# A changed product layout, a copied-and-transposed receptance, and one Newton step fewer in a one-core RWKV + mixture-of-experts block

## The chip, the cores and the metric

The kernel runs on one core of one Trainium2 chip. The metric is the device time of one execution in microseconds (us). The kernel before ran at a median of 959.49 us over 2 runs (959.31 to 959.67); the execution that was profiled took 957.15 us.

The core has TensorE for matmuls and transposes (PE in the rows, its weight loads PEld), VectorE (DVE), ScalarE (ACT), GpSimd (POOL), and SyncE (SP), which here only issues transfers. Each works through its own list of instructions in order and meets the others at semaphores.

## What is computed

A residual block over x of shape (8, 1024, 128) in float32: first an RWKV-like attention with 16 heads of 8 channels, then a mixture of 8 experts (two per token) with one shared expert. Cut to the parts that matter here:

```python
r = (xr @ Wr.T)    # xr, xk, xv: x mixed with the row before it
k = (xk @ Wk.T)
v = (xv @ Wv.T)
def step(state, inp):               # one chunk of time
    rc, kc, vc = inp
    att = rc @ kc
    yc = att * Wmat @ vc + rc @ state * wb
    new_state = ws * state + kc * wk @ vc
    return (new_state, yc)
...
mean = y.mean(axis=-1, keepdims=True)      # over the 8 channels of a head
var = y.var(axis=-1, keepdims=True)
yn = (y - mean) / jnp.sqrt(var + EPS)      # the group norm
yn = yn * ln_w + ln_b
out = (yn * g) @ Wo.T
...
x = x + layernorm(attention(layernorm(x)))
x = x + layernorm(experts(layernorm(x)))
```

Wmat holds, per head, decay powers below the diagonal and a bonus on it.

## The kernel before

Tokens are worked on in 16 tiles of 512 (128 times by 4 batch rows). There are four stages, one behind the other: the attention (tiles 0 to 15), the router rounds (group norm, output projection, shared expert, choice of experts, scatter of rows), the expert stage over 71 blocks of 256 rows, and a final sum with a layer norm. The order on each engine is written out by hand as Python loops; nothing is planned by a program.

**Attention.** Within a chunk the product att * Wmat @ vc is not formed by way of att. GpSimd makes, for each pair of heads, the 8 by 8 outer products z = k[n] v[m] of each token (`a_z`, L482, 8 a tile, six buffers). TensorE multiplies each with the decay table of its head (`a_D`, three PSUM banks). VectorE multiplies the result by r[n] (`a_P`, L853, 8 a tile, each 512 elements a partition), and sums over n with one reduction for every two products (`a_y`, L861, 4 a tile, 1024 elements in, 128 out). In z, D and the product, m lies innermost and n outside it: the sum over n reads its eight terms at a step of eight floats.

Around it, for each tile t: VectorE takes the moments of tile t+2 (`a_stats`, L824 and L829); GpSimd makes its inverse deviation (`a_rstd`, L452 to L464) between the third and the fourth `a_z`; ScalarE normalises it (`a_xn`); TensorE transposes it into PSUM bank A (`a_xT`, L1299); ScalarE and VectorE split it into two half-precision parts (`a_xh` L604, `a_xl` L835). `a_proj` gives k, v and r of tile t+1, one quarter at a time, in two banks, and ScalarE copies them out (`a_kvr`, L635). `a_gT` gives the gate. From tile 2 on a state of the earlier chunks adds to the output: `a_rT` gives r transposed in bank A (six matmuls of 512 columns, from the projection's weights again), `a_rTd` (L845) decays it, `a_YI` multiplies it with the state in bank S, and `a_yi` (L886) adds that. `a_U` and `a_um` (L872) use bank S too, so `a_YI` waits for `a_um`.

The order on TensorE in a tile is: a_rT, D0, proj 0, D1, U, D2, proj 1, D3, YI, proj 2, D4, proj 3, D5, xT, D6, gT, D7. The order on VectorE is: stats, rTd, P0, P1, y0, um, P2, P3, y1, P4, P5, y2, S (L879), P6, xl, P7, y3, yi. I call the four reductions of a tile y0 to y3. The next tile's a_rT waits for this tile's `a_xl`, since both use bank A. All plain matmuls go through the helper at L1290.

**Router rounds.** Round i does the group norm of tile i, the residual and norm of tile i-1 and the routing of tile i-2. VectorE finds 1/sqrt of the group variance from an integer guess (`r_norm_guess`) and three Newton steps (`r_newton`, L1013, L1015, L1017, three instructions of 64 elements each), then scales y (`r_yn`, L1024), which TensorE transposes (L1428).

The copy out of the projection and the order of a tile's start on TensorE read:

```python
act.activation(kvr[t % 2]..., bkK[q % 2][:, 0:3 * C]..., ACT.Copy, scale=FC_DESCALE)   # a_kvr, L635
if t >= 2:
    a_rT(t)
a_D(t, 0)
if ahead_1:
    a_proj(t + 1, 0)
```

Of the kernel before, what the change touches and what calls it, by code (L numbers as in the profile page):

```python
# [8 lines left out]
ALU = mybir.AluOpType  # L9
ACT = mybir.ActivationFunctionType  # L10
# [56 lines left out]
def build(nc, x, maa_k, maa_v, maa_r, maa_g, decay, faaaa, wr, wk, wv, wg, wo, ln_w, ln_b,  # L67
          wfc_s, bfc_s, wproj_s, bproj_s, w_router, wfc, bfc, wproj, bproj, out):
    ctx = ExitStack()
    with ctx:  # L70
# [45 lines left out]

        WORK = 16100
        work = sb("work", [P, WORK])
        cut_at = [0]

        def cut(n, dt=F32, of=None):
# [20 lines left out]
        w128 = cut(1)  # L142
        hmask = cut(C)
        rTd = cut(TOK)
        kdec = cut(TOK)
# [82 lines left out]
            "a_stats a_mv a_ve a_rstd a_nm a_xc a_xn a_xT a_xh a_edge a_xl a_p a_kvr a_gT a_g "  # L228
            "a_rT a_rTd a_z a_D a_P a_y a_kdec a_U a_um a_S a_YI a_yi "
            "r_set r_const bp_in bp_hi bp_lo "  # L230
# [194 lines left out]
        def _(pool):  # L425
# [41 lines left out]
            def a_edge(t):  # L467

                pool.wait_ge(s["a_p"], Q * (t - 1))
                pool.wait_ge(s["a_gT"], t - 1)  # L470
                pool.wait_ge(s["a_xl"], t - 1)
                if t >= 4:
                    pool.wait_ge(s["a_rT"], t - 3)
                pool.tensor_copy(xT4[t % 2][:, :, :, 0], xT4[t % 2][:, :, :, P]).then_inc(s["a_edge"], 1)

            def a_z(t, hp):
                n = H // 2 * t + hp
                if hp == 0:
                    pool.wait_ge(s["a_kvr"], Q * (t + 1))
                if n >= ZB:  # L480
                    pool.wait_ge(s["a_D"], n - ZB + 1)
                pool.tensor_tensor(  # L482
                    z[n % ZB].rearrange("p (g n m) -> p g n m", n=N, m=N),
                    pair_of(of_head(t, KK), hp).rearrange("p (g n) -> p g n", n=N).unsqueeze(3).to_broadcast([P, 2 * Q, N, N]),
                    pair_of(of_head(t, VV), hp).rearrange("p (g m) -> p g m", m=N).unsqueeze(2).to_broadcast([P, 2 * Q, N, N]),
                    ALU.mult).then_inc(s["a_z"], 1)
# [115 lines left out]
        def _(act):  # L602
# [216 lines left out]
        def _(dve):  # L819
# [18 lines left out]
            def a_rTd(t):  # L838

                dve.wait_ge(s["a_rT"], t - 1)  # L840
                if t == 2:
                    dve.wait_ge(s["dtab_done"], H + 3)
                else:
                    dve.wait_ge(s["a_YI"], t - 2)
                dve.tensor_tensor(rTd.rearrange("p (q s) -> p q s", q=Q), bkA[:, :].rearrange("p (q s) -> p q s", q=Q),  # L845
                                  rtab.unsqueeze(1).to_broadcast([P, Q, P]), ALU.mult).then_inc(s["a_rTd"], 1)

            def a_P(t, hp):
                n = H // 2 * t + hp
                dve.wait_ge(s["a_D"], n + 1)  # L850
                if n >= 4:
                    dve.wait_ge(s["a_y"], (n - 4) // 2 + 1)
                dve.tensor_tensor(pp[n // 2 % 2][:, n % 2 * TOK:(n % 2 + 1) * TOK].rearrange("p (g m) -> p g m", m=N),  # L853
                                  bkD[n % ND][:, :].rearrange("p (g m) -> p g m", m=N),
                                  pair_of(of_head(t, RR), hp).unsqueeze(2).to_broadcast([P, 2 * Q * N, N]),
                                  ALU.mult).then_inc(s["a_P"], 1)

            def a_y(t, g):
                n = H // 4 * t + g
                dve.wait_ge(s["a_P"], 2 * n + 2)  # L860
                dve.tensor_reduce(tile_of(yres, t)[:, g * P:(g + 1) * P].rearrange("p (g m) -> p g m", m=N),  # L861
                                  pp[n % 2].rearrange("p (g n m) -> p g m n", n=N, m=N), AX.X, ALU.add)\
                   .then_inc(s["a_y"], 1)
# [51 lines left out]
            for n in range(4):  # L915
                dve.wait_ge(s["w_hi_done"], 2 * n + 2)
                for d in range(2):
# [10 lines left out]
                              ahead[:, :].unsqueeze(1).to_broadcast([P, H, P]), ALU.mult).then_inc(s["dtab_done"], 1)  # L928
            dve.tensor_scalar(rtab, rtab, FC_DESCALE, 0.0, ALU.mult, ALU.add).then_inc(s["dtab_done"], 1)
            dve.wait_ge(s["dtab_done"], 2)  # L930
# [79 lines left out]
            def r_newton(u, k):  # L1010
                n = R_N * u + 3 + 3 * k
                dve.wait_ge(s["r_n"], n)
                dve.tensor_tensor(gsq, grs, grs, ALU.mult).then_inc(s["r_n"], 1)  # L1013
                dve.wait_ge(s["r_n"], n + 1)
                dve.tensor_tensor(gtm, gsq, hvn, ALU.mult).then_inc(s["r_n"], 1)  # L1015
                dve.wait_ge(s["r_n"], n + 2)
                dve.scalar_tensor_tensor(out=grs, in0=gtm, scalar=1.5, in1=grs, op0=ALU.add, op1=ALU.mult)\  # L1017
                   .then_inc(s["r_n"], 1)
# [100 lines left out]
            for i in range(TILES + 2):  # L1119
# [168 lines left out]
        def _(pe):  # L1288
# [18 lines left out]
            def a_proj(t, q):  # L1307
# [314 lines left out]
```

## Time and profile before

| | us |
|---|---|
| median of 2 runs | 959.49 |
| the profiled execution | 957.15 |
| its span | 955.4 |
| attention, from its first decay matmul (29.3) to the last `a_yi` (315.2) | 285.9 |
| router rounds and the setting up of the expert stage (to about 598) | 283 |
| expert stage (to about 885) and final stage (to 955.4) | 357 |

| busy in the span | PE | DVE | ACT | POOL |
|---|---|---|---|---|
| us | 712.1 | 742.7 | 399.2 | 554.3 |
| share | 75% | 78% | 42% | 58% |

The shares are means over stages that have different limits, so they tell little by themselves. The profiled time is 1.75 us longer than its span: what lies around the program. Times in rows count from the start of the span. TensorE's matmuls are pipelined, so the durations of neighbours overlap; the distance between starts tells what one costs.

### The profile page before, as it was taken

To read this page: it belongs to the slowest core of one execution; us is meant where nothing else is said; L and a number is where in the kernel's file an instruction comes from. 1 tells how busy PE (TensorE), PEld (TensorE's weight loads), DVE (VectorE), ACT (ScalarE), POOL (GpSimd) and SP (SyncE) were. 2 spreads that over 40 slices of the span, in tenths; PEclk is the share of its full clock that TensorE was granted. 3 is DMA by queue.
4 is the path that set the end of the run, shared out by engine and by line. 5 is a ranking of instruction groups with operands and counts; after the bars stand their busy time and mean duration, and the time that the engine had idled before them with its cause. 6 is when DMAs were issued, how large, how long until landed. Compare 5 with 4: busy or idle time off the path is not lost.

```text
span 955.4 us, 19577 instructions
## 1 busy us (share of the span) xinstructions
PE 712.1 (75%) x5905; PEld 539.1 (56%) x5905; DVE 742.7 (78%) x1783; ACT 399.2 (42%) x938; POOL 554.3 (58%) x634
## 2 busy tenths in 40 slices
PE   3988889898988276777768671899999999999100
PEld 2656666566656155665657451677777777777100
DVE  4898998999899689888888873566666666666597
ACT  6333233223320156555564650444444444444154
POOL 2676566656663117777767786255555555555565
PEclk9999999999999578878798886899999999999655
DMA  7600000000000101111111112222222222221585
GB/s 210 180 1 1 1 0 2 1 1 1 1 1 1 39 24 46 57 46 59 59 47 59 46 60 89 71 69 68 65 72 68 63 67 74 65 69 43 160 234 150
DMA packets 73470, 56.62 MB, mean 59 GB/s; under 512 B 9742, under 2 KB 67898, under 8 KB 73372
## 3 DMA queue, kind: packets, MB, share of 16 engines
q1 hardware_dynamic: 64732, 37.53, 14.2%
q0 software_dynamic: 8640, 17.84, 5.8%
q8 instruction: 54, 0.88, 0.4%
q14 instruction: 44, 0.36, 0.1%
HBM read 27.13 MB, written 24.02 MB: 54 GB/s over the span
## 4 chain that ended last, share of the span: by engine, by line
PE 54%; DVE 22%; issue 11%; POOL 7%; ACT 3%; DMA 1%; SPq 1%; DVEq 0%; ACTq 0%; POOLq 0%
PE bank L1290 50%; DVE work L853 3%; POOL routed_rows L564 3%; DVE xres L1042 2%; PE bank L1428 2%; PE bank L1542 2%; DVE work L994 1%; POOL work L482 1%; DVE work L1015 1%; DVE work L1017 1%; DVE work L1024 1%; DVE work L1062 1%; ACT work L604 1%; DVE work L1074 1%; POOL gres L454 1%
## 5 line engine op out<-in xcount | busy, mean ns | idle before, releaser
L1290 PE MATMUL bank<-work 128*128 128x256 f32 (+10 forms) x1596 | 288.9, 328 | 74.0 <-issue 23.7
L1290 PEld LDWEIGHTS bank<-work 128*128 128x128 f16 (+1 forms) x1596 | 193.1, 142 | 173.3 <-issue 53.4
L585 POOL DMA_INDIRECT routed_out<-work,gres x142 | 158.7, 1117 | 137.8 <-DVE work L1237 115.7
L792 ACT ACTIVATE gres<-bank,pcol 128x256 f32<-128x256 f32 x284 | 111.5, 474 | 151.7 <-PE bank L1290 151.7
L482 POOL TENSOR_TENSOR work<-work 128x512 f32<-128x512 f32 x128 | 139.8, 1115 | 48.4 <-ACT work L635 46.9
L564 POOL DMA_INDIRECT routed_rows<-work x128 | 139.4, 1089 | 37.6 <-issue 36.9
L1290 PE MATMUL bank<-wexp,gres 128*128 x1704 | 133.0, 222 | 0.2
L861 DVE TENSOR_REDUCE yres<-work 128x128 f32<-128x1024 f32 x64 | 128.8, 2012 | 2.2
L1224 DVE TENSOR_SCALAR gres<-gres 128x1024 f16<-128x1024 f32 x71 | 49.3, 695 | 94.8 <-ACT gres L792 94.8
L1290 PEld LDWEIGHTS bank<-wexp,gres 128*128 128x128 f16 x1704 | 107.0, 97 | 16.8 <-issue 1.2
L1290 PE MATMUL bank<-gres,wexp 128*128 128x256 f16 x852 | 109.5, 278 | 2.6 <-issue 0.7
L853 DVE TENSOR_TENSOR work<-bank,work 128x512 f32<-128x512 f32 x128 | 84.3, 682 | 16.5 <-PE bank L1290 16.4
L635 ACT ACTIVATE work<-bank 128x384 f32<-128x384 f32 x64 | 31.2, 489 | 150.8 <-PE bank L1290 150.8
L1290 PEld LDWEIGHTS bank<-gres,wexp 128*128 x852 | 77.3, 99 | 26.5 <-issue 11.1
L1229 DVE SCALAR_TENSOR_TENSOR gres<-gres 128x1024 f16<-128x1024 f32 x71 | 86.2, 1215 | 0.1
L547 POOL TENSOR_TENSOR work<-work,neghalf 128x4 f32<-128x4 f32 x32 | 33.2, 1037 | 60.6 <-DVE work L994 60.5
L1290 PE MATMUL bank<-wexp,work 128*128 128x128 f16 x768 | 60.5, 241 | 3.6 <-DVE work L1115 3.6
L1428 PE MATMUL bank<-ident,work 128*128 128x128 f32 x64 | 17.3, 425 | 58.5 <-DVE work L1024 58.5
L1290 PEld LDWEIGHTS bank<-wexp,work 128*128 128x128 f16 x768 | 55.0, 110 | 4.8 <-DVE work L1115 4.3
L1428 PEld LDWEIGHTS bank<-ident,work 128*128 128x128 f32 x64 | 11.1, 212 | 66.1 <-DVE work L1024 53.2
L1290 PE MATMUL bank<-work,wexp 128*128 128x512 f16 x192 | 48.1, 388 | 0.0
L735 ACT ACTIVATE work<-bank,pcol 128x512 f32<-128x512 f32 x64 | 43.1, 673 | 9.6 <-PE bank L1290 9.6
(174 smaller groups left out, 1031.1 us busy)
## 6 DMA issues: line engine op xcount, KB each, us to landing
gres<-routed_rows SPq DMA_DIRECT2D x71, 130.0 KB
work<-routed_out SPq DMA_DIRECT2D x32, 256.0 KB, 3.3
xres<-in_L_attn_x SPq DMA_DIRECT2D x16, 256.0 KB, 4.9
work<-work SPq DMA_DIRECT2D x16, 256.0 KB, 2.6
out<-work SPq DMA_DIRECT2D x16, 256.0 KB, 2.5
routed_out<-work,gres POOLq DMA_INDIRECT x142
wexp<-in_L_ffn_Wfc SPq DMA_DIRECT2D x8, 256.0 KB, 6.1
wexp<-in_L_ffn_Wproj SPq DMA_DIRECT2D x8, 256.0 KB, 5.8
```

The costliest lines, as they stand in the source:

```text
L482: pool.tensor_tensor(z[n % ZB].rearrange("p (g n m) -> p g n m", n=N, m=N), pair_of(of_head(t, KK), hp).rearrange("p (g n) -> p g n", n=N) ...
L547: pool.tensor_tensor(rs, var, neghalf[:, :], ALU.pow).then_inc(s[s_out], 1)
L564: pool.indirect_dma_start(xe, bass.IndirectOffsetOnAxis(ap=slotu[u % RB][:, g:g + 1], axis=0), rows[u % RB][k][:, q * ROW:(q + 1) * ROW], ...
L585: pool.indirect_dma_start(ye, bass.IndirectOffsetOnAxis(ap=rin[i % IN][:, r * ROW + C + 1:r * ROW + C + 2].bitcast(U32), axis=0), yout[i % ...
L735: act.activation(h32[j], bkF[n % NF][:, :], ACT.Gelu_apprx_tanh, bias=pcol[:, b:b + 1], scale=FC_DESCALE).then_inc(s["c_gelu"], 1)
L792: act.activation(eg[i % 2][:, j * BLK:(j + 1) * BLK], bkEF[2 * (i % 2) + j // 2][:, (j % 2) * BLK:(j % 2 + 1) * BLK], ACT.Gelu_apprx_tanh, ...
L853: dve.tensor_tensor(pp[n // 2 % 2][:, n % 2 * TOK:(n % 2 + 1) * TOK].rearrange("p (g m) -> p g m", m=N), bkD[n % ND][:, :].rearrange("p (g ...
L861: dve.tensor_reduce(tile_of(yres, t)[:, g * P:(g + 1) * P].rearrange("p (g m) -> p g m", m=N), pp[n % 2].rearrange("p (g n m) -> p g m n", ...
L1224: dve.tensor_scalar(ehh[p], eg[p], H_SCALE, 0.0, ALU.mult, ALU.add).then_inc(s["e_hi"], 1)
L1229: dve.scalar_tensor_tensor(out=ehl[p], in0=eg[p], scalar=H_SCALE, in1=ehh[p], op0=ALU.mult, op1=ALU.subtract).then_inc(s["e_lo"], 1)
L1290: return pe.matmul(o, lhsT, rhs, start=start, stop=stop, **k)
L1428: i = pe.transpose(bkT[:, q * P:(q + 1) * P], yn[:, q * P:(q + 1) * P], ident[:, :])
```

## The change

Four edits, the first three in the attention.

1. **Layout.** z, D and the product now have n innermost and m outside it. `a_z` takes v where it took k and the other way round; `a_P` repeats r over m in the middle of its pattern instead of at the innermost place; `a_y` sums eight floats that lie side by side.
2. **r transposed.** ScalarE copies the r part of each projected quarter once more, as it lies in PSUM, into a new tile `rtok` (`a_rb`, ahead of `a_kvr`, tiles 2 to 15, 56 copies of 128x128). `a_rT` transposes `rtok` with four instructions instead of computing r again with six matmuls. GpSimd's `a_edge` no longer waits for `a_rT`; `a_proj` waits for `a_rb` as well as `a_kvr`.
3. **A table.** `rtab` is not multiplied by FC_DESCALE any more, since `rtok` is already scaled.
4. **Newton.** Two steps instead of three, with other constants; in the step the plain product (L1015) becomes a product with a constant.

```diff
-NEWTON = 3
+NEWTON = 2
+STEP = ((2 * 0.703952253, 0.703952253 * 2.38924456), (1.0, 1.5 + 3 * 2.0 ** -23))
-GUESS = 0x5F3759DF - (1 << 22) + (1 << 30)
+GUESS = 0x5F1FFFF9 - (1 << 22) + (1 << 30)
+        rtok = cut(TOK)
             # a_edge
-                if t >= 4:
-                    pool.wait_ge(s["a_rT"], t - 3)
             # a_z
-                    z[n % ZB].rearrange("p (g n m) -> p g n m", n=N, m=N),
-                    pair_of(of_head(t, KK), hp).rearrange("p (g n) -> p g n", n=N).unsqueeze(3).to_broadcast([P, 2 * Q, N, N]),
-                    pair_of(of_head(t, VV), hp).rearrange("p (g m) -> p g m", m=N).unsqueeze(2).to_broadcast([P, 2 * Q, N, N]),
+                    z[n % ZB].rearrange("p (g m n) -> p g m n", m=N, n=N),
+                    pair_of(of_head(t, VV), hp).rearrange("p (g m) -> p g m", m=N).unsqueeze(3).to_broadcast([P, 2 * Q, N, N]),
+                    pair_of(of_head(t, KK), hp).rearrange("p (g n) -> p g n", n=N).unsqueeze(2).to_broadcast([P, 2 * Q, N, N]),
             # a_kvr, behind its waits
+                if t >= 2:
+                    if t >= 3 and q == 0:
+                        act.wait_ge(s["a_rT"], t - 2)
+                    act.activation(rtok[:, q * C:(q + 1) * C], bkK[q % 2][:, RR * C:(RR + 1) * C], ACT.Copy,
+                                   scale=FC_DESCALE).then_inc(s["a_rb"], 1)
             # a_P
-                                  pair_of(of_head(t, RR), hp).unsqueeze(2).to_broadcast([P, 2 * Q * N, N]),
+                    pair_of(of_head(t, RR), hp).rearrange("p (g n) -> p g n", n=N).unsqueeze(2).to_broadcast([P, 2 * Q, N, N]),
             # a_y
-                dve.tensor_reduce(tile_of(yres, t)[:, g * P:(g + 1) * P].rearrange("p (g m) -> p g m", m=N),
-                                  pp[n % 2].rearrange("p (g n m) -> p g m n", n=N, m=N), AX.X, ALU.add)\
+                dve.tensor_reduce(tile_of(yres, t)[:, g * P:(g + 1) * P],
+                                  pp[n % 2].rearrange("p (g n) -> p g n", n=N), AX.X, ALU.add)\
             # r_newton
-                dve.tensor_tensor(gtm, gsq, hvn, ALU.mult).then_inc(s["r_n"], 1)
+                dve.scalar_tensor_tensor(out=gtm, in0=gsq, scalar=STEP[k][0], in1=hvn, op0=ALU.mult, op1=ALU.mult)
-                    r_newton(i, 2)
             # a_proj
+                if n >= 2 * Q + 2:
+                    pe.wait_ge(s["a_rb"], n - 2 * Q - 1)
             # a_rT
+                pe.wait_ge(s["a_rb"], Q * (t - 1))
                 pe.wait_ge(s["a_xl"], min(t + 2, TILES))
-                for d, at in ((0, slice(1, X1)), (1, slice(0, P))):
-                    i = three(bkA[:, :]..., wp4[:, d, 0, RR * C:...], wp4[:, d, 1, RR * C:...], xT4[...], xT4[...], d == 0, d == 1)
+                for q in range(Q):
+                    i = pe.transpose(bkA[:, q * P:(q + 1) * P], rtok[:, q * P:(q + 1) * P], ident[:, :])
```

On TensorE, at the start of a tile (the first rows are D6, a_gT and D7 of the tile before, the last one is proj 0), there stood before:

```order
L1290 MATMUL bank<-work 128x256 [waits a_P,a_z]
L1290 MATMUL bank<-work 128x256
L1290 MATMUL bank<-work 128x512 [waits a_g]
L1290 MATMUL bank<-work 128x512 x5
L1290 MATMUL bank<-work 128x256 [waits a_P,a_z]
L1290 MATMUL bank<-work 128x256
L1290 MATMUL bank<-work 128x512 [waits a_xl]
L1290 MATMUL bank<-work 128x512 x5
L1290 MATMUL bank<-work 128x256 [waits a_P,a_z]
L1290 MATMUL bank<-work 128x256
L1290 MATMUL bank<-work 128x384 [waits a_kvr,a_xl]
```

and with the change (L1339 is the new a_rT, L1295 the helper of matmuls):

```order
L1295 MATMUL bank<-work 128x256 [waits a_P,a_z]
L1295 MATMUL bank<-work 128x256
L1295 MATMUL bank<-work 128x512 [waits a_g]
L1295 MATMUL bank<-work 128x512 x5
L1295 MATMUL bank<-work 128x256 [waits a_P,a_z]
L1295 MATMUL bank<-work 128x256
L1339 MATMUL bank<-ident,work 128x128 [waits a_xl,a_rb]
L1339 MATMUL bank<-ident,work 128x128 x3
L1295 MATMUL bank<-work 128x256 [waits a_P,a_z]
L1295 MATMUL bank<-work 128x256
L1295 MATMUL bank<-work 128x384 [waits a_rb,a_kvr,a_xl]
```

The place of a_rT stays; its instructions and its waits change.

On ScalarE, in one tile with the change (L640 is the new copy, L642 `a_kvr`, L611 to L619 `a_xn`, L605 `a_xh`, L648 the gate):

```order
L640 ACTIVATE work<-bank 128x128 [waits a_U,a_P,a_kdec,a_rT,a_z,a_p]
L642 ACTIVATE work<-bank 128x48x8
L640 ACTIVATE work<-bank 128x128 [waits a_p]
L642 ACTIVATE work<-bank 128x48x8
L611 ACTIVATE xres<-xres,work 128x128 [waits a_nm]
L611 ACTIVATE xres<-xres,work 128x128 x3
L613 ACTIVATE meanres<-work 128x4
L619 ACTIVATE work<-xres,work 128x128 [waits a_xc,a_rstd,a_xT]
L619 ACTIVATE work<-xres,work 128x128 x3
L640 ACTIVATE work<-bank 128x128 [waits a_p]
L642 ACTIVATE work<-bank 128x48x8
```

Before, the rows of L640 were not there; now each of the four quarters is copied twice, and the copy that GpSimd waits for is the second.

## Rows read from the trace of the kernel before

**Rows 1.** Chain that ended last, 177 to 200 us: start, length, what.

```profile
180.23 4.82 PE bank L1290 x28
...
185.08 0.70 DVE work L853
...
189.07 0.61 DVE work L835
...
189.73 5.96 PE bank L1290 x32
...
197.04 1.13 PE bank L1290 x4
198.18 0.67 issue
```

**Rows 2.** Timeline, 177 to 200 us: start, length, engine, line, operation, idle before.

```profile
190.31 2.00 DVE L861 TENSOR_REDUCE yres<-work 128x128 f32<-128x1024 f32 x1
...
192.95 0.86 DVE L824 BATCH_NORM_STATS2 work<-xres 128x6 f32<-128x128 f32 x4
...
194.51 0.20 POOL L452 TENSOR_SCALAR work<-work 128x4 f32<-128x4 f32 x1 [5.11 <-DVE work L829]
...
198.06 0.69 DVE L872 TENSOR_TENSOR work<-bank,work 128x512 f32<-128x512 f32 x1
```

**Rows 3.** PE, PEld, DVE, ACT, POOL busy, granted clock, DMA: tiles 2 to 13; two rounds.

```profile
60.08:282.80 222.72, 195.67 (x1056) 138.30 (x1057) 205.85 (x300) 68.30 (x180) 135.53 (x157) 1.00 0.00 1
...
457.39:488.09 30.70, 22.81 (x222) 18.43 (x221) 26.43 (x101) 16.97 (x30) 22.25 (x24) 0.83 0.17 53
```

**Rows 4.** Groups of instructions by form: count, busy us, mean ns, idle before.

```profile
L482 POOL TENSOR_TENSOR work<-work 128x512 f32<-128x512 f32 x128 | 139.8, 1115 | 48.4 <-ACT work L635 46.9 <-PE bank L1290 1.5
...
L861 DVE TENSOR_REDUCE yres<-work 128x128 f32<-128x1024 f32 x64 | 128.8, 2012 | 2.2
...
L853 DVE TENSOR_TENSOR work<-bank,work 128x512 f32<-128x512 f32 x128 | 84.3, 682 | 16.5 <-PE bank L1290 16.4
...
L994 DVE TENSOR_REDUCE work<-work 128x64 f32<-128x512 f32 x16 | 10.8, 676 | 5.8 <-ACT work L702 5.8
...
L845 DVE TENSOR_TENSOR work<-bank,work 128x512 f32<-128x512 f32 x14 | 9.3, 663 | 0.0
...
L1091 DVE TENSOR_REDUCE work<-work 128x8 f32<-128x64 f16 x16 | 4.0, 253 | 0.0
...
L1093 DVE TENSOR_REDUCE work<-work 128x8 f32<-128x64 f32 x16 | 3.3, 208 | 0.0
...
L655 ACT ACTIVATE work<-bank,mixes 128x128 f16<-128x128 f32 x6 | 1.7, 357 | 0.0
```

**Rows 5.** Timeline of TensorE, two short stretches (184.4 to 187, 189.5 to 191.5).

```profile
184.88 0.60 PE L1299 MATMUL bank<-ident,work 128*128 128x128 f32 x4
...
189.73 2.13 PE L1290 MATMUL bank<-work 128*128 128x512 f16 x9 [1.22 <-DVE work L835]
```

**Rows 6.** Timeline of VectorE, last reductions of tiles 14 and 15.

```profile
298.26 2.02 DVE L861 TENSOR_REDUCE yres<-work 128x128 f32<-128x1024 f32 x1
...
312.51 1.98 DVE L861 TENSOR_REDUCE yres<-work 128x128 f32<-128x1024 f32 x1
```

**Rows 7.** Chain, router rounds: Newton and TensorE pieces.

```profile
488.09 4.50 PE bank L1290 x44
...
500.36 0.23 DVE work L1013
...
501.13 0.70 DVE work L1024
...
502.99 5.53 PE bank L1290 x44
...
518.79 4.51 PE bank L1290 x44
```

**Rows 8.** Timeline, router round: the transposes behind the Newton steps.

```profile
501.88 1.12 PE L1428 MATMUL bank<-ident,work 128*128 128x128 f32 x4 [2.75 <-DVE work L1024]
```

More of the change, by code:

```diff
@@ L114, in build @@
         wob = sb("wob", [P, C])
-        WORK = 16100
+        WORK = 16300
         work = sb("work", [P, WORK])
@@ L228, in build @@
             "a_stats a_mv a_ve a_rstd a_nm a_xc a_xn a_xT a_xh a_edge a_xl a_p a_kvr a_gT a_g "
-            "a_rT a_rTd a_z a_D a_P a_y a_kdec a_U a_um a_S a_YI a_yi "
+            "a_rb a_rT a_rTd a_z a_D a_P a_y a_kdec a_U a_um a_S a_YI a_yi "
             "r_set r_const bp_in bp_hi bp_lo "
@@ L840, in a_rTd @@
                 dve.wait_ge(s["a_rT"], t - 1)
-                if t == 2:
-                    dve.wait_ge(s["dtab_done"], H + 3)
-                else:
+                if t >= 3:
                     dve.wait_ge(s["a_YI"], t - 2)
@@ L852, in a_P @@
                     dve.wait_ge(s["a_y"], (n - 4) // 2 + 1)
-                dve.tensor_tensor(pp[n // 2 % 2][:, n % 2 * TOK:(n % 2 + 1) * TOK].rearrange("p (g m) -> p g m", m=N),
-                                  bkD[n % ND][:, :].rearrange("p (g m) -> p g m", m=N),
-                                  pair_of(of_head(t, RR), hp).unsqueeze(2).to_broadcast([P, 2 * Q * N, N]),
-                                  ALU.mult).then_inc(s["a_P"], 1)
+                dve.tensor_tensor(
+                    pp[n // 2 % 2][:, n % 2 * TOK:(n % 2 + 1) * TOK].rearrange("p (g m n) -> p g m n", m=N, n=N),
+                    bkD[n % ND][:, :].rearrange("p (g m n) -> p g m n", m=N, n=N),
+                    pair_of(of_head(t, RR), hp).rearrange("p (g n) -> p g n", n=N).unsqueeze(2).to_broadcast([P, 2 * Q, N, N]),
+                    ALU.mult).then_inc(s["a_P"], 1)
             def a_y(t, g):
@@ L928, in _ @@
                               ahead[:, :].unsqueeze(1).to_broadcast([P, H, P]), ALU.mult).then_inc(s["dtab_done"], 1)
-            dve.tensor_scalar(rtab, rtab, FC_DESCALE, 0.0, ALU.mult, ALU.add).then_inc(s["dtab_done"], 1)
             dve.wait_ge(s["dtab_done"], 2)
@@ L1014, in r_newton @@
                 dve.wait_ge(s["r_n"], n + 1)
-                dve.tensor_tensor(gtm, gsq, hvn, ALU.mult).then_inc(s["r_n"], 1)
+                dve.scalar_tensor_tensor(out=gtm, in0=gsq, scalar=STEP[k][0], in1=hvn, op0=ALU.mult, op1=ALU.mult)\
+                   .then_inc(s["r_n"], 1)
                 dve.wait_ge(s["r_n"], n + 2)
-                dve.scalar_tensor_tensor(out=grs, in0=gtm, scalar=1.5, in1=grs, op0=ALU.add, op1=ALU.mult)\
+                dve.scalar_tensor_tensor(out=grs, in0=gtm, scalar=STEP[k][1], in1=grs, op0=ALU.add, op1=ALU.mult)\
                    .then_inc(s["r_n"], 1)
@@ L1328, in a_rT @@
             def a_rT(t):
+                pe.wait_ge(s["a_rb"], Q * (t - 1))
                 pe.wait_ge(s["a_xl"], min(t + 2, TILES))
-                for d, at in ((0, slice(1, X1)), (1, slice(0, P))):
-                    i = three(bkA[:, :].rearrange("p (q s) -> p q s", q=Q), wp4[:, d, 0, RR * C:(RR + 1) * C],
-                              wp4[:, d, 1, RR * C:(RR + 1) * C], xT4[t % 2][:, 0, :, at], xT4[t % 2][:, 1, :, at],
-                              d == 0, d == 1)
+                for q in range(Q):
+                    i = pe.transpose(bkA[:, q * P:(q + 1) * P], rtok[:, q * P:(q + 1) * P], ident[:, :])
                 i.then_inc(s["a_rT"], 1)
@@ L1339, in a_D @@
                 if n == 0:
-                    pe.wait_ge(s["dtab_done"], H + 3)
+                    pe.wait_ge(s["dtab_done"], H + 2)
                     pe.wait_ge(s["late_ev"], 3)
```

## The prediction

> **What bounds the kernel now.** I read the chain of waits first, since the busy shares mix stages. In the attention the chain repeats every tile, 18.6 us long, and crosses from TensorE to VectorE and back [rows 1]. TensorE is busy 195.67 of 222.72 us in tiles 2 to 13, VectorE 205.85 [rows 3], 92%: neither is full, yet each waits for the other. Three waits of TensorE make the loop:
>
> - a_rT waits for `a_xl`, which ends at 189.68 (189.07 + 0.61). Behind P5 at 185.08 VectorE does y2, S, P6 and `a_xl`, 4.6 us [rows 1]; TensorE is idle for 1.22 us at the end of it [rows 5].
> - D3 waits for its z. GpSimd had stood still for 5.11 us, because its `a_rstd` lies ahead of that z and needs VectorE's stats, which began at 192.95, behind y3 [rows 2]. D3 runs at 197.04 [rows 1].
> - YI waits for `a_um`, which ended at 198.75, behind y0 [rows 2]; TensorE stood for 0.67 us [rows 1].
>
> Each runs through one reduction: y2, y3, y0. Only y1 is hidden, since P5 behind it waits for TensorE's D5 (the 4.82 us from YI to D5 in [rows 1]).
>
> In the router rounds the whole Newton sequence is in the chain, and TensorE is idle for 2.75 us until the scaled y is there [rows 7, 8].
>
> **Edit 1, the reduction.** y costs 2012 ns for 1024 elements read at a step of eight floats [rows 4]. What would it cost side by side? Two contiguous reductions, 64 elements in 208 ns and 512 in 676, give (676 - 208) / 448 = 1.045 ns an element. From there 512 elements more make 676 + 535 = 1211 ns. That the step is to blame has a row of its own: L1091 sums 64 elements at a step of eight and takes 253 ns, 45 more than the contiguous 208; 45 / 64 x 1024 = 720 ns more, and 1211 + 720 = 1931, near the measured 2012 [rows 4]. So I take 1.21 us, a saving of 0.80 for each of 64 reductions; the ends are 0 (the layout has nothing to do with it) and 0.84 (2012 less 1.15 us, if the pipeline hides a little more).
>
> The Trainium skill (Advanced Engine Details and Errata, Memory Cachelines) says that SBUF has 16-byte lines and that an access pattern pays when each element lies on a new line. It gives no amount, and it would also make L1091, whose halves lie 16 bytes apart, slow, as its row shows. By its rule the sum is the same as mine.
>
> P keeps its 682 ns: it still reads each r eight times, only in another order, and L845, whose second operand is repeated in the middle as the new P's is, takes 663 [rows 4]. Its ends are 19 ns less and 19 more. z changes places of v and k in one and the same pattern: 0.
>
> Now the loop, with R the start of a_rT (189.73).
> - P5 to the next R: 4.65 less 0.80 (y2) = 3.85. TensorE's own work behind D5 (xT, D6, gT, D7) would let it start after some 3.3 us (4.65 less the 1.22 idle, less overlap), so VectorE decides.
> - R to stats: 3.22 less 0.80 (y3) = 2.42. From there the z of D3 follows 4.09 later as now (192.95 to 197.04): R + 6.51.
> - stats to the end of `a_um`: 5.80 (192.95 to 198.75) less 0.80 (y0) = 5.00, so YI starts at R + 7.42 + 0.09 = 7.51. By D3's side it is R + 6.51 + about 0.97 = 7.48. The same.
> - YI to P5: 4.85, TensorE's own work (180.23 to 185.08), unchanged.
>
> Sum 7.51 + 4.85 + 3.85 = 16.21 against 18.62: 2.41 us a tile, three reductions of four. From R of tile 2 (60.08) to R of tile 14 (282.80) [rows 3] there are 12 tiles: **28.9 us**.
>
> Ahead of it, tiles 0 and 1 have no YI. Up to P5 of tile 0 TensorE has work without a pause. Then y2 and y3 of tile 0 and y2 of tile 1 lie ahead of the first R: three reductions, less a little where TensorE comes level: **2.3 us**.
>
> Behind R of tile 14 there are no stats, no `a_um`, no S: nine reductions until the end at 315.2. VectorE would save nine times 0.80, but tile 14's D7 can't end before TensorE's own work, about 13.6 us behind R (8 D of 0.86, two proj of 0.98, YI 0.9, gT 1.3, and the xT and the other two proj, which still belong to tile 15). P7 then starts there instead of at about 14.8 (the y3 of 298.26 less 0.7, against R at 282.80 [rows 3, 6]): 1.1. From y3 of tile 14 to y3 of tile 15 (298.26 to 312.51 [rows 6]) it is four reductions, 3.2, and the last y3 itself 0.8: **5.1 us**.
>
> **Edit 2, r transposed.** TensorE: nine matmuls in 2.13 us give 0.22 each [rows 5], so six cost 1.32. Four transposes of 128x128 in float32 show 0.60 from first start to last end [rows 5]. Saving at least 0.72 a tile. It lies in the stretch from R to D3, where TensorE would be ready at R + 6.8 with the old a_rT and 6.0 with the new. GpSimd's z comes at 6.51. So it is worth 0.2 to 0.3 a tile of what I have counted under edit 1; alone, with the slow reductions, it would be worth nothing. **0 more.**
>
> ScalarE: 56 copies of 128x128 out of PSUM. L655 of that size and source takes 357 ns [rows 4], 1.4 us a tile on an engine that is busy for 68.30 of 222.72 us [rows 3]. What is queued behind them: `a_kvr` comes 0.36 later, then z0 of the next tile, since GpSimd waits for the fourth copy. Its cover is the 5.11 us that GpSimd waits anyway [rows 2], of which 2.4 remain or more when stats come 0.8 sooner relative to R and z0 0.36 later. `a_xn` comes later by twice 0.36 and has more than 3 us until `a_xT`; `a_xh` comes behind `a_xT`, itself behind D5, and D5 ends as late as the fourth copy. **0**, ends 0 and 14 times 0.36 = 5 us.
>
> **Edit 3**: one VectorE instruction in the setting up, where the first D waits for ScalarE's copies: **0**.
>
> **Edit 4, Newton.** A step runs from 500.36 to 501.13, 0.77 us of chain [rows 7], and TensorE waits for it in every round [rows 8]. 16 x 0.77 = **12.3 us**. What is late next: TensorE still stands 2.0 us before those transposes, so VectorE stays in the chain. GpSimd does its scatters between two deviations and would be full at about 13.3 us a round; rounds now take 15.4 and would take 14.6. The product with a constant in place of the plain one: 0, ends -0.3 and +0.3.
>
> **Sum**: 28.9 + 2.3 + 5.1 + 12.3 = 48.6. From 957.15 that is 908.6. The median of the runs shown is 2.3 us above the profiled execution, so the new median may be 909 to 911; I forecast **908.6**.
>
> **Rivals.** A measurement of this kernel tells about 2% from no change: the limits are 940 and 979.
>
> - *TensorE's clock in the rounds.* TensorE's part of a round is 4.50 in one and 5.53 in the next, and rounds start 14.9 and 15.8 apart (488.09, 502.99, 518.79) [rows 7]. The same four transposes take 1.12 us behind the 2.75 us pause [rows 8] and 0.60 in the attention [rows 5]. The granted clock is 1.00 there, 2.4 GHz throughout, and 0.83 over two rounds [rows 3], so part of each round ran at 1.2 GHz. With pauses 0.77 shorter some falls may stay away. If all did over 13 rounds, it gave (0.5 + 0.5) x 13 = 13 more: 895. If all rounds were of the long kind, 13 x 0.45 = 6 less: 914. The Trainium skill (TensorE: Matmul & The Clock Gate, The HAM clock gate) has the clock follow how busy the array has been, which speaks for the former. A partial gain, about 900, gets 0.14; it is not in the forecast, because one cannot tell where the falls will lie.
> - *The reduction gains half or nothing.* The step is not the cause, or only partly. For: the two rows that show it have 64 elements, another type, and 16 bytes of step. Half: 957.15 - 12.3 - 18.1 = 926.7, chance 0.09. Nothing: 944.8, 0.05. The Trainium skill (VectorE: DVE Perf Modes, The perf-mode tier table) knows one speed for this operation, whatever its layout, and by it nothing were to be had. Against: 2012 is far over what 1.045 ns an element gives.
> - *The copies delay the loop*, 0.36 in each of 14 tiles: 914, chance 0.04.
> - *GpSimd becomes the bound: slower than before.* z now reads v at the place of k; were z slowed by that, GpSimd's tile of 8 z and 2.7 us of other work would grow. z takes 1.07 to 1.12 [rows 4]. From 2.0 us on, 8 z + 2.7 is over 18.6 and decides. At double, 2.13, a tile takes 19.7; 16 x 1.1 - 12.3 = 5 more: 963. Nothing in the rows makes two like patterns differ so much: 0.01.
>
> The remaining 0.67 is the forecast. Its own range, with a loop anywhere from 15.9 to 16.6 us, is 900 to 917. For 8 in 10 I take in the clock and half of the reduction: **895 to 926**. Faster by over 2%: 0.67 + 0.14 + 0.09 + 0.04 = 0.94; within 2%: 0.05; slower: 0.01.
>
> **What will show it.** L861's successor at 1.21 us; tiles 16.2 apart at a_rT; the idle ahead of a_rT 0.5 instead of 1.2, and D3 and YI close to the ends of z and `a_um`; 56 copies of about 0.36 with no wait at their heels; six Newton instructions a round, rounds of 14.6 on average, the pause ahead of L1428 2.0. I am wrong if the reductions stay above 1.5, if tiles come at over 17, or if P or z have grown.

## The result, and the profile after

The changed kernel ran at a median of 909.04 us (two runs, 907.50 and 910.57) against 959.49. The ratio is 0.9474, with a 95% interval of 0.9405 to 0.9543: 5.3% faster. The execution that was profiled took 907.50 us, its span 905.8; before, 957.15 and 955.4. The difference of the two spans, 49.65 us, lies here (each border is the start of the instruction named; the last scaled y is the last `r_yn`):

| stretch | before, us | after, us | saved | forecast |
|---|---|---|---|---|
| start of the span to the first decay matmul | 29.28 | 30.10 | -0.8 | 0 |
| from there to `a_xl` of tile 3 | 30.07 | 28.11 | 2.0 | 2.3 |
| `a_xl` of tile 3 to that of tile 15, 12 tiles | 222.72 | 194.60 | 28.1 | 28.9 |
| from there to the last `a_yi` | 32.45 | 27.60 | 4.9 | 5.1 |
| last `a_yi` to the last scaled y of the router rounds | 233.12 | 218.01 | 15.1 | 12.3 |
| the rest | 407.8 | 407.4 | 0.4 | 0 |

The first row is no work of the change: in the eleven profiled executions below, the first decay matmul starts anywhere from 29.0 to 30.6 us. The last row is not either, and in those executions it takes anywhere from 407.0 to 410.5 us. So an agreement of the whole sum within a microsecond or two is in part chance; the rows between are the ones to read.

The groups of instructions of the profile after (line, engine, operation, tiles, shapes and count; then busy us, mean ns of one, idle before):

```profile
L483 POOL TENSOR_TENSOR work<-work 128x512 f32<-128x512 f32 x128 | 134.2, 1071 | 40.1 <-ACT work L642 40.1
L858 DVE TENSOR_TENSOR work<-bank,work 128x512 f32<-128x512 f32 x128 | 84.9, 683 | 30.5 <-PE bank L1295 30.5
L867 DVE TENSOR_REDUCE yres<-work 128x128 f32<-128x1024 f32 x64 | 78.1, 1220 | 2.2
L495 POOL TENSOR_TENSOR work<-work 128x512 f32<-128x512 f32 x14 | 20.6, 1473 | 0.0
L640 ACT ACTIVATE work<-bank 128x128 f32<-128x128 f32 x56 | 15.6, 279 | 106.1 <-PE bank L1295 106.1
L885 DVE SCALAR_TENSOR_TENSOR work<-work 128x512 f32<-128x512 f32 x12 | 8.9, 744 | 0.0
```

The reduction (L867) went from 2012 ns to 1220 [rows 4], 9 ns above the 1211 of the forecast. P (L858, 683 against 682) stayed. One row is strange: `a_kdec` on GpSimd (L495, it multiplies k by a table of decays), which the change did not touch, takes 1473 ns; before it took 1049. z (L483) fell from 1115 to 1071. L885 is `a_S`, called S here, which brings the state forward by one chunk on VectorE. Both oddities come back below.

One tile in the timeline after, which answers to [rows 2] and [rows 5]:

```profile
172.45 0.63 PE L1339 MATMUL bank<-ident,work 128*128 128x128 f32 x4 [0.51 <-DVE work L842]
174.79 0.86 DVE L831 BATCH_NORM_STATS2 work<-xres 128x6 f32<-128x128 f32 x4
176.36 0.20 POOL L455 TENSOR_SCALAR work<-work 128x4 f32<-128x4 f32 x1 [3.32 <-DVE work L836]
178.89 5.81 PE L1295 MATMUL bank<-work 128*128 128x256 f32 x32 [0.38 <-POOL work L483]
179.11 0.68 DVE L878 TENSOR_TENSOR work<-bank,work 128x512 f32<-128x512 f32 x1
188.68 0.63 PE L1339 MATMUL bank<-ident,work 128*128 128x128 f32 x4 [0.51 <-DVE work L842]
```

Three things are to be seen. From one a_rT to the next it is 188.68 - 172.45 = 16.23 us (forecast 16.21). The idle ahead of a_rT is 0.51 instead of 1.22, that ahead of D3 0.38. And TensorE then shows no idle time: YI begins at 179.89, when `a_um` (L878) has just ended at 179.79. The third of the three waits is gone, by 0.1 us.

Busy time over two equal pieces of the router rounds, a long one and a short one (length, then PE, PEld, DVE, ACT, POOL, granted clock, DMA share, GB/s):

```profile
383.10:398.40 15.30, 12.22 (x110) 10.01 (x110) 12.45 (x48) 8.47 (x16) 10.75 (x13) 0.78 0.17 54
398.40:412.50 14.10, 11.03 (x110) 8.78 (x110) 12.35 (x48) 8.46 (x16) 10.64 (x13) 0.88 0.18 58
```

Before, every second round was long, 15.8 against 14.9. Now 2 of the last 11 are long, 15.3 and 15.5, and the others 14.1. The short form is the old short form less one Newton step (14.9 - 0.77 = 14.1). In the long one the same 110 matmuls were busy for 12.22 us instead of 11.03, at a lower granted clock (0.78 against 0.88).

### The profile page after: what moved, and what is told of

Same layout as the page of the kernel before. It is cut to its first block, busy times and chain, and to the rows that moved or that the text cites. A ratio compares the mean times of both kernels' runs of the same rounds, so it can differ in the third digit from the quotient of the medians.

```text
span 905.8 us, 19583 instructions
## 1 busy us (share of the span) xinstructions
PE 697.1 (77%) x5877; PEld 534.1 (59%) x5877; DVE 682.0 (75%) x1734; ACT 408.6 (45%) x994; POOL 549.2 (61%) x634
## 4 chain that ended last, share of the span: by engine, by line
PE 42%; POOL 24%; issue 15%; DVE 13%; ACT 3%; DMA 1%; SPq 1%; POOLq 0%; DVEq 0%; ACTq 0%
PE bank L1295 40%; POOL routed_rows L565 15%; DVE work L858 3%; DVE yres L867 2%; POOL work L548 2%; POOL gres L457 2%; PE bank L1548 2%; POOL work L483 1%; POOL work L457 1%; DVE work L831 1%; DVE work L885 1%; DVE yres L892 1%; ACT work L822 1%; DVE work L842 1%; POOL gres L455 1%
## 5 line engine op out<-in xcount | busy, mean ns | idle before, releaser
L1295 PE MATMUL bank<-work 128*128 128x256 f32 (+10 forms) x1512 | 269.1, 325 | 47.7 <-issue 16.5
L1295 PEld LDWEIGHTS bank<-work 128*128 128x128 f32 (+1 forms) x1512 | 184.5, 145 | 131.4 <-issue 43.1
L483 POOL TENSOR_TENSOR work<-work 128x512 f32<-128x512 f32 x128 | 134.2, 1071 | 40.1 <-ACT work L642 40.1
L565 POOL DMA_INDIRECT routed_rows<-work x128 | 134.7, 1053 | 37.7 <-issue 37.7
L1295 PE MATMUL bank<-wexp,gres 128*128 x1704 | 133.2, 222 | 0.2
L1295 PEld LDWEIGHTS bank<-wexp,gres 128*128 128x128 f16 x1704 | 107.0, 97 | 16.9 <-issue 1.2
L1295 PE MATMUL bank<-gres,wexp 128*128 128x256 f16 x852 | 109.6, 278 | 2.5 <-issue 0.3
L858 DVE TENSOR_TENSOR work<-bank,work 128x512 f32<-128x512 f32 x128 | 84.9, 683 | 30.5 <-PE bank L1295 30.5
L1295 PEld LDWEIGHTS bank<-gres,wexp 128*128 x852 | 77.0, 99 | 26.8 <-issue 11.0
L867 DVE TENSOR_REDUCE yres<-work 128x128 f32<-128x1024 f32 x64 | 78.1, 1220 | 2.2
L548 POOL TENSOR_TENSOR work<-work,neghalf 128x4 f32<-128x4 f32 x32 | 33.4, 1044 | 50.4 <-DVE work L999 50.0
L640 ACT ACTIVATE work<-bank 128x128 f32<-128x128 f32 x56 | 15.6, 279 | 106.1 <-PE bank L1295 106.1
L1295 PE MATMUL bank<-wexp,work 128*128 128x128 f16 x768 | 59.8, 240 | 3.9 <-DVE work L1121 3.9
L1295 PEld LDWEIGHTS bank<-wexp,work 128*128 128x128 f16 x768 | 54.3, 109 | 5.0 <-DVE work L1121 4.6
L1434 PE MATMUL bank<-ident,work 128*128 128x128 f32 x64 | 14.7, 371 | 44.5 <-DVE work L1030 44.5
L1295 PE MATMUL bank<-work,wexp 128*128 128x512 f16 x192 | 48.2, 388 | 0.0
L1548 PE MATMUL bank<-ident,gres 128*128 128x128 f32 x142 | 27.8, 278 | 22.8 <-DMA gres<-routed_rows 22.8
```

Source lines behind the costliest of these rows:

```text
L483: pool.tensor_tensor(z[n % ZB].rearrange("p (g m n) -> p g m n", m=N, n=N), pair_of(of_head(t, VV), hp).rearrange("p (g m) -> p g m", m=N) ...
L548: pool.tensor_tensor(rs, var, neghalf[:, :], ALU.pow).then_inc(s[s_out], 1)
L565: pool.indirect_dma_start(xe, bass.IndirectOffsetOnAxis(ap=slotu[u % RB][:, g:g + 1], axis=0), rows[u % RB][k][:, q * ROW:(q + 1) * ROW], ...
L867: dve.tensor_reduce(tile_of(yres, t)[:, g * P:(g + 1) * P], pp[n % 2].rearrange("p (g n) -> p g n", n=N), AX.X, ALU.add)\
L1295: return pe.matmul(o, lhsT, rhs, start=start, stop=stop, **k)
L1548: k = pe.transpose(bkEX[i % 2][:, r * P:(r + 1) * P], rin[i % IN][:, r * ROW:r * ROW + C], ident[:, :])
```

## The experiments

Each ratio is to the kernel before, measured beside it on the same chip. All but e5 ran four or more times. "Tiles apart" is the time from P5 of one tile to P5 of the next, over tiles 3 to 13.

**One edit at a time (e1 to e4).** e1 is the kernel before with z, P and y of the new layout. e2 is the kernel before with the copies and transposes of r. e3 is the kernel before with two Newton steps. e4 is e1 and e3 together, so it lacks only edit 2:

```diff
 # e4 against the changed kernel
-                    act.activation(rtok[:, q * C:(q + 1) * C], bkK[q % 2][:, RR * C:(RR + 1) * C], ACT.Copy, ...)
-                    i = pe.transpose(bkA[:, q * P:(q + 1) * P], rtok[:, q * P:(q + 1) * P], ident[:, :])
+                    i = three(bkA[:, :]..., wp4[:, d, 0, RR * C:(RR + 1) * C], ...)     # six matmuls, as before
```

> The kernel before with the new layout of z, product and reduction alone; a_rT stays six matmuls, three Newton steps. Main theory (three of four reductions a tile lie in the loop, 0.80 us each; the shorter a_rT only lets TensorE be ready for D3 in time): D3 comes at R + 6.8 instead of 6.4, so tiles are 16.4 to 16.6 us apart instead of 18.6; about 928 us (926 to 931). Rival (TensorE's own work bounds the new loop): 0.72 to 0.9 us a tile worse than both edits together, tiles 17.0 to 17.1 apart, 935 to 937. Rival (the shorter reduction was not what helped): 945 or more.

Measured: 934.36 us, ratio 0.9723 (0.9693 to 0.9752), tiles 16.99 apart. That is next to the first rival's 17.0 to 17.1 and 935 to 937, and 6 us above mine.

> The kernel before with r copied and transposed alone (old layout, three Newton steps). Main theory: VectorE is late at all three waits, so TensorE only stands idle longer: 959 us (958 to 961), tiles still 18.6 apart, TensorE idle longer ahead of D3. Rival (TensorE's work lies in the loop): 0.72 to 0.9 less a tile, 947 to 950. Rival (the copies on ScalarE delay the loop by 0.28 a tile): 963.

Measured: 960.39, ratio 1.0004 (0.9989 to 1.0018), tiles 18.74 apart against 18.62. Alone it gives nothing, as expected.

> The kernel before with two Newton steps alone. Main theory: 16 steps of 0.77 us, all in the chain, 12.3 less: 947.2; with TensorE's clock staying up in the second half of the rounds some 3 us more, 944. Rival (GpSimd's scatters take over as the bound): rounds over 14.6 on average, 949 or more.

Measured: 945.98, ratio 0.9835 (0.9801 to 0.9869). That is 14 us less, between the two numbers of the main theory; rounds are 14.26 apart on the average of the last eleven, against 15.37.

> The changed kernel with the old a_rT (six matmuls, no copies by ScalarE). Main theory: 3 to 4 us slower than the changed kernel, since D3 comes 0.2 to 0.3 later a tile: 912 to 913. Rival (TensorE's work counts in full): 10 to 12 slower, 919 to 921. Rival (the copies cost more than the transposes save): at or below 909.

Measured: 920.05, ratio 0.9574 (0.9549 to 0.9600), tiles 16.99 apart. So edit 2 is worth 10 us (by the ratios) to 11 us (by the medians) on top of the others, three times what I had said and again the rival's number. Is it TensorE's shorter work, then? The chain of e4 in one tile (start, length, what) says otherwise:

```profile
172.70 0.70 DVE work L855
...
174.57 1.49 DVE work L882
176.06 0.60 DVE work L855
176.66 0.61 DVE work L837
177.27 0.05 issue
177.31 12.36 PE bank L1293 x70
189.67 0.02 issue
189.70 0.70 DVE work L855
```

L855 at 172.70 and at 189.70 is P5, that at 176.06 P6, L882 is S, L837 is `a_xl`; y2 lies in the gap behind P5. From a_rT at 177.31 to P5 at 189.70 TensorE works without a wait, 12.39 us; in the changed kernel, from 172.45 to the P5 at 184.74, it is 12.29, with its wait ahead of D3 included. TensorE's longer a_rT therefore costs this kernel 0.1 us a tile. From P5 to a_rT it is 4.61 us against 3.94, and there S takes 1.49 us where it took 0.74. Nothing in the code of S changed. The timelines show what stands beside it, first e4, then the changed kernel:

```profile
174.46 1.05 POOL L496 TENSOR_TENSOR work<-work 128x512 f32<-128x512 f32 x1
174.57 1.49 DVE L882 SCALAR_TENSOR_TENSOR work<-work 128x512 f32<-128x512 f32 x1
175.46 1.52 POOL L484 TENSOR_TENSOR work<-work 128x512 f32<-128x512 f32 x1
```

```profile
186.60 0.74 DVE L885 SCALAR_TENSOR_TENSOR work<-work 128x512 f32<-128x512 f32 x1
186.66 1.59 POOL L495 TENSOR_TENSOR work<-work 128x512 f32<-128x512 f32 x1
```

In e4 `a_kdec` (L496) starts 0.11 ahead of S and takes its usual 1.05. S, which takes 0.74 when nothing holds it, ends 0.55 behind the recorded end of `a_kdec`, as if it had begun its work only when `a_kdec` was nearly through; and the z behind (L484) is stretched from 1.05 to 1.52. In the changed kernel S starts 0.06 ahead of `a_kdec`, takes 0.74, and `a_kdec` is stretched to 1.59. It is so in each of the eleven tiles with both. Of the two engines' instructions, whichever begins first holds up the other one. The kernel before does it too, at no cost to S: S begins 0.90 behind `a_kdec`, overlaps only its end, and the z behind it takes 1.56 (twelve such z are what raised the mean of z to 1115 ns):

```profile
168.22 1.05 POOL L494 TENSOR_TENSOR work<-work 128x512 f32<-128x512 f32 x1
169.12 0.73 DVE L879 SCALAR_TENSOR_TENSOR work<-work 128x512 f32<-128x512 f32 x1
169.22 1.56 POOL L482 TENSOR_TENSOR work<-work 128x512 f32<-128x512 f32 x1
```

With these rows the collision could have been worked out beforehand: y2 lies between P5 and S, so 0.80 us off y2 moves S from 0.90 to 0.10 behind the start of `a_kdec`, and 0.11 is what e4 shows.

S reads both its operands from SBUF, and so does `a_kdec`; P, which reads one from PSUM, keeps its 682 to 683 ns beside z before and after. The Trainium skill (GPSIMD Engine Reference, 1. Specifications; Trainium Architecture — The Big Picture, What this means for kernel authors) names both halves of this: GpSimd shares its SBUF interfaces with VectorE and contends with VectorE instructions of two SBUF inputs, and the shared pair of ports is an exclusive lock. The rows agree. The prediction left them out.

**Which half of edit 2 does it (e11, e12)?** If S's turn decides, it is the delay by ScalarE's copies that gains the time, not the transposes. e11 is e4 plus copies that nothing reads. e12 is the changed kernel with the copy behind `a_kvr`:

```diff
 # e12, a_kvr
-                    act.activation(rtok[:, q * C:(q + 1) * C], ...)
                 act.activation(kvr[t % 2]...[:, :, q, :], ...)
+                    act.activation(rtok[:, q * C:(q + 1) * C], ...)
```

> The kernel of e4 (new layout, two Newton steps, a_rT with six matmuls) plus ScalarE's 56 copies of r ahead of a_kvr, which nothing reads. Theory A (VectorE's S and a GpSimd instruction exclude each other; the copies delay GpSimd's list by 0.28 us, so S starts just ahead of a_kdec, not just behind it): S takes 0.74 instead of 1.49, a_kdec 1.6 instead of 1.05, tiles 16.3 to 16.4 apart instead of 17.0, 910 to 911. Theory B (the shorter work of TensorE made the gain of edit 2): nothing, 920.

Measured: 909.50, ratio 0.9469 (0.9453 to 0.9485), tiles 16.25 apart, S 744 ns, `a_kdec` 1474 on average. Ten us faster than e4 by work that serves nothing.

> The changed kernel with each copy of r behind the a_kvr of its quarter instead of ahead of it: the same instructions, the same transposes, but GpSimd's first z is not delayed. Theory A: a_kdec starts ahead of S, S takes 1.5, tiles 16.8 to 17.0 apart, 917 to 919. Theory B: as the changed kernel, 909.

Measured: 917.55, ratio 0.9552 (0.9536 to 0.9568), tiles 16.99 apart. Its timeline has e4's picture again (and in e1, which lacks the copies as well, S takes 1491 ns on average):

```profile
175.22 1.05 POOL L495 TENSOR_TENSOR work<-work 128x512 f32<-128x512 f32 x1
175.33 1.49 DVE L885 SCALAR_TENSOR_TENSOR work<-work 128x512 f32<-128x512 f32 x1
```

Theory A holds both ways. From the first decay matmul to the last `a_yi` the attention takes 260.5 us in e4, 251.5 with the copies that nothing reads (e11), 259.4 with the transposes and the copies one place later (e12), and 250.3 in the changed kernel. So 9 of the 10 us are the early copies and 1 is the transposes; the rest of what separates the medians lies in the router rounds and behind them, where these kernels do the same.

The shift is smaller than a copy takes. A copy of r starts 0.17 ahead of the `a_kvr` that it delays, though it is recorded with 0.28:

```profile
183.87 0.28 ACT L640 ACTIVATE work<-bank 128x128 f32<-128x128 f32 x1 [1.18 <-PE bank L1295]
184.04 0.48 ACT L642 ACTIVATE work<-bank 128x384 f32<-128x384 f32 x1
```

`a_kdec` begins 1.76 behind P5 in e4 and in e12, and 1.92 in e11 and in the changed kernel, while S begins 1.86 behind P5 in all four. So the copies moved GpSimd's list by 0.16 us, and that let S in by 0.06 us.

**The step of a reduction (e5).** e5 is the kernel before in which y0 sums eight floats side by side, y1 at a step of two floats, y2 at four, and y3 at eight as before. So three of the four sums take other products than the reference's, and the kernel serves for its times alone:

```diff
+                elif g == 1:    # g == 2: m=4 in place of m=2
+                    i = dve.tensor_reduce(tile_of(yres, t)[:, g * P:(g + 1) * P].rearrange("p (g m) -> p g m", m=2),
+                                          pp[n % 2].rearrange("p (g n m) -> p g m n", n=N, m=2), AX.X, ALU.add)
```

> The kernel before, with y0 reading its 1024 products side by side, y1 at a step of two floats, y2 at four, y3 at eight as before; count and output size stay the same, and y0 to y2 sum other products than the reference does. Main theory (the step in bytes is the cause): y0 1.21 us, y3 2.01; if a line of 16 bytes is what counts and two reads of one line suffice, y1 is 1.21 as well and y2 (16 bytes) 2.01. Rival (a gradual cost): y1 and y2 between. Rival (not the step but the number of levels of the pattern): y1 and y2 both at 2.01.

Measured: steps of one and of two floats 1220 ns each, of four 1994, of eight 2002. In the groups of instructions, these are y3 (L871), y2 (L868), y1 (L865) and y0 (L862):

```profile
L871 DVE TENSOR_REDUCE yres<-work 128x128 f32<-128x1024 f32 x16 | 32.0, 2002 | 0.6
L868 DVE TENSOR_REDUCE yres<-work 128x128 f32<-128x1024 f32 x16 | 31.9, 1994 | 0.5
...
L865 DVE TENSOR_REDUCE yres<-work 128x128 f32<-128x1024 f32 x16 | 19.5, 1220 | 0.6
L862 DVE TENSOR_REDUCE yres<-work 128x128 f32<-128x1024 f32 x16 | 19.5, 1220 | 0.6
```

So it is no gradual cost, nor one of the levels of the pattern, which y1 and y2 have alike: a step of 8 bytes is free, at 16 and at 32 bytes each element costs 0.76 ns more. Steps between 8 and 16 bytes were not tried. This agrees with what the prediction cited from the Trainium skill (Advanced Engine Details and Errata, Memory Cachelines), and now there is an amount. Tiles were 17.80 apart with y0 and y1 short, in a single run of 949.25 us.

**One Newton step (e6).**

```diff
-NEWTON = 2
+NEWTON = 1
-                    r_newton(i, 1)
```

> The changed kernel with one Newton step instead of two, so the inverse deviation is coarse. Main theory: the steps are still in the chain, but GpSimd's scatters now end as late as VectorE asks for the second deviation, so 0.57 to 0.77 a round: 9 to 12 less, 897 to 900. Rival (VectorE alone is the bound): 12.3 or more less, 896.7. Rival (GpSimd is the bound already, as the chain that ended last seems to say): 909.

Measured: 896.59, ratio 0.9335 (0.9314 to 0.9357), 12.4 less than the changed kernel's 909.04. By its time this is the number of the rival, VectorE alone as the bound: most rounds are 13.3 long, which is also the short round of the changed kernel less one step (14.1 - 0.77). What speaks for GpSimd is its list, in which two deviations and eight scatters follow one another without a wait (some rows of a round and the start of the next):

```profile
402.19 1.04 POOL L548 TENSOR_TENSOR work<-work,neghalf 128x4 f32<-128x4 f32 x1
403.43 1.03 POOL L565 DMA_INDIRECT routed_rows<-work  x1 [0.20 <-issue]
...
408.54 1.04 POOL L548 TENSOR_TENSOR work<-work,neghalf 128x4 f32<-128x4 f32 x1
...
414.51 0.96 POOL L565 DMA_INDIRECT routed_rows<-work  x1 [0.30 <-issue]
415.49 1.05 POOL L548 TENSOR_TENSOR work<-work,neghalf 128x4 f32<-128x4 f32 x1
```

415.49 - 402.19 = 13.3 us is the bound that the prediction named, and the waits bear it out. Over nine rounds of the changed kernel GpSimd's deviations (L548) wait 13.0 us for VectorE; over nine rounds of e6 they never do, and VectorE waits 9.4 us for them. So GpSimd is the bound of e6, at a length that happens to be the rival's too. I had expected 9 to 12. What I left out is the clock, granted at 0.99 here against 0.86 and 0.83:

```profile
353.50:473.50 120.00, 89.32 (x987) 65.25 (x985) 105.28 (x390) 75.44 (x134) 100.16 (x108) 0.99 0.19 61
```

```profile
354.80:484.30 129.50, 100.96 (x990) 81.28 (x990) 112.32 (x424) 76.37 (x137) 96.47 (x108) 0.86 0.18 57
```

(The first is e6, the second the changed kernel over nine rounds; [rows 3] has 0.83 for two rounds of before.) With three steps TensorE stood 2.75 us ahead of the transposes, with two 1.98, with one about 1.2 at most. The shorter the pause, the higher the mean granted clock between its levels of 1.2 and 2.4 GHz, and the fewer long rounds there are. e3, which has two steps as well, also shows 0.86. That the pause is the cause was not tried apart from the steps.

**Which waits are left (e7, e10, e9).** e7 takes the moments of tile t+3 between y1 and P4; e10 puts `a_xl` right behind P5; e9 does e7, puts `a_um` ahead of y0, and orders P5, S, `a_xl`, P6, y2:

```diff
 # e9; e7 has the a_stats lines alone
-                    a_stats(t + 2)
+                    if t < 2:
+                        a_stats(t + 2)
...
                 a_P(t, 1)
-                a_y(t, 0)
                 if more:
                     a_um(t)
+                a_y(t, 0)
...
                 a_y(t, 1)
+                if 1 <= t and t + 3 < TILES:
+                    a_stats(t + 3)
                 a_P(t, 4)
                 a_P(t, 5)
-                a_y(t, 2)
                 if more and t >= 2:
                     a_S(t)
-                a_P(t, 6)
                 if more:
                     a_xl(t + 2)
+                a_P(t, 6)
+                a_y(t, 2)
                 a_P(t, 7)
```

> The changed kernel with the moments of tile t+3 taken in tile t, between y1 and P4 where VectorE waits for TensorE, instead of those of tile t+2 at the start of tile t. Main theory: D3's z is no longer late, a_um ends 1.3 earlier, TensorE's idle 0.38 ahead of D3 goes: 0.4 to 0.5 a tile, 15.8 apart, 903 to 905. Rival (VectorE is the bound by its total): no gain, 909.

Measured: 899.47, ratio 0.9378 (0.9353 to 0.9404), tiles 15.48 apart. 0.76 a tile instead of 0.4 to 0.5: the way from a_rT to P5 fell from 12.29 to 11.53, TensorE's bare work. The idle of 0.38 in the row is measured to the modelled end of a matmul. From start to start the wait had cost more: from the last matmul ahead of D3 to the first of D3 0.71 us against 0.16 in e7, from there to the second 0.32 against 0.22, and 0.1 at YI. The 11.53 also says what became of the shorter a_rT: e4, with six matmuls and no wait, takes 12.39, so the transposes save TensorE 0.86 a tile, and in the changed kernel D3's wait ate 0.76 of it.

> The changed kernel with a_xl right behind P5, ahead of P6, y2 and S. TensorE's idle 0.51 ahead of a_rT goes. Main theory: P7, y3 and the stats come no earlier for it, so D3's z comes as late as before and TensorE waits there instead: nothing, 908 to 910. Rival (each idle stretch counts by itself): 0.5 a tile, 902.

Measured: 918.37, ratio 0.9561 (0.9537 to 0.9586), tiles 16.99 apart: not nothing, but 9 us slower than the changed kernel. VectorE now waits for ScalarE's `a_xh` and is held up in S again (the chain of one tile; L605 is `a_xh`, L842 `a_xl`, L867 y2, L885 S, its visible 1.07 of 1.15):

```profile
173.93 0.61 ACT work L605
...
174.56 0.04 DVE work L842
...
175.85 1.13 DVE yres L867
176.98 1.07 DVE work L885
```

Both fall on the way from P5 to the moments, 0.34 and 0.41, which sum to the 0.75 a tile. The idle that the edit took from a_rT was not in the loop of this kernel: its chain, like that of the changed kernel, runs from P5 through VectorE's list to the moments, over GpSimd to D3, and passes by a_rT. In e7, where D3 waits no more, the chain runs through a_rT, and there the idle counts: e9 takes it away, with two moves more, and gains another 0.5 a tile.

> The changed kernel with VectorE's order of a tile changed in three places: the moments of tile t+3 between y1 and P4 (as in e7), a_um ahead of y0, and behind P5 first S, then a_xl, P6 and y2. TensorE should find a_xl ready at a_rT: its idle 0.51 and what it costs to start again go, tiles 14.9 to 15.1 apart against 15.48 in e7, which is TensorE's own work; 891 to 894. Rival (VectorE has no slack left, or S is held up by GpSimd and takes P5's place in the loop): 15.4 or more, 899.

Measured: 894.36, ratio 0.9299 (0.9278 to 0.9320), tiles 14.98 apart. Over five tiles TensorE is busy all the time:

```profile
88.00:162.87 74.87, 74.87 (x432) 57.31 (x431) 69.94 (x126) 31.18 (x95) 56.16 (x66) 1.00 0.00 1
```

74.87 / 5 = 14.97 us is what its matmuls take. It rests on the transposes: with the six matmuls of before it would be some 15.8 (an estimate, with the 0.86 of above). By the ratios to the kernel before, 0.9299 against 0.9474, this is 1.8% faster than the changed kernel, and the fastest kernel here that does the same arithmetic.

## Why the prediction came out

**The sum** was 48.6 us, the spans of the profiled executions differ by 49.65, the medians by 50.45.

**Edit 1, the reduction: right.** 1.21 forecast, 1.22 measured, and e5 shows the step of 16 bytes and more as the cause. P and the unhindered z (1.07) stayed. The 1.15 us at its upper end has no row, and makes a saving of 0.86 and not 0.84; nothing hangs on it.

**The loop: right for the kernel as changed.** R to stats 2.34 (2.42 forecast), stats to D3 4.10 (4.09), P5 to R 3.94 (3.85), and D3's side and `a_um`'s side a tie within 0.1. Three of four reductions: (18.62 - 16.24) / 3 = 0.79 each. e7 and e10 bear out which waits hold the loop of the changed kernel: D3's does, a_rT's alone does not.

**Edit 2, "worth 0.2 to 0.3 a tile": wrong in size and in cause.** The step that failed is the one that took S at its old 0.74 us and asked of ScalarE's copies only whom they make late. Without edit 2, S would have run into `a_kdec` and cost 0.67 a tile (e4), and the forecast sum for edit 1 silently held edit 2's share. That the total came out is luck in this sense: the kernel was changed with the copies ahead of `a_kvr`, and S came in 0.06 us ahead of `a_kdec`. With the copy one place behind (e12), the same prediction would have been 9 us too low, though inside its range. TensorE's part of the edit, on which I had argued, is 0.1 a tile (12.39 against 12.29).

**Edit 4, Newton: 12.3 forecast, 15.1 in the profiled execution.** The steps are right, the short rounds shrank by 0.8. The rest is the clock rival come true in part, and for less than the 8 us that it gave to a partial gain: rounds were 1.05 shorter on the average of the last eleven ((547.6 - 378.5) / 11 = 15.37 and (498.4 - 340.8) / 11 = 14.33), of which the step is 0.77 and the other 0.28 come from fewer long rounds, 3 us in all. The row of two rounds [rows 3] and the pause of 2.75 us [rows 8] had shown that there was something to gain.

**Rivals.** That the layout gives nothing, or half, fell with the row of L867. GpSimd as the bound fell in the attention (z 1071 ns), and is real in the rounds from 13.3 us on (e6). The copies are recorded with 279 ns, not 357, put `a_kvr` off by 0.17, and did not delay the loop; their delay helped it.

## What to carry to other kernels

Lay out a sum on VectorE so that its float32 terms lie at most 8 bytes apart; then count, in the chain of waits, how many such sums stand between a wait and its release, since only these pay. Before an edit is costed, look for VectorE instructions with two operands in SBUF on that chain: their time depends on which GpSimd instruction has just started, so that a shift of a tenth of a microsecond anywhere upstream can be worth a percent. From the rows of before, work out where such an instruction will start once the one ahead of it is shorter.

## What the runs showed that I had not expected

- A VectorE instruction with two SBUF operands (S, 0.73 to 0.75 us when nothing holds it) takes 1.49 us when a GpSimd `tensor_tensor` has started 0.11 us earlier, and in turn stretches one that starts 0.06 us behind it from 1.05 to 1.59 us. The order of the two starts decides; by the kernel, S lay at 0.74, 0.86, 0.88, 1.15 or 1.49 us on average.
- Work that nobody reads can make a kernel faster: 56 copies, 10 us (e11 against e4).
- The reduction's cost jumps between a step of 8 bytes (1220 ns) and 16 bytes (1994 ns) and does not rise further at 32 bytes (2002).
- In the router rounds the mean granted clock rose from 0.83 to 0.86 to 0.99 as TensorE's pause shrank by about 0.77 us a time.
